# Quantising FFN weights between the steps of the cross attention, and loading them back by transposing DMAs

### What does this kernel compute?

```
x = x + xattn(layernorm(x), ctx, itok)
x = x + attn(layernorm(x))
x = x + ffn(layernorm(x))

def qlinear(qx, scale_x, scale, W, idx, out_idx):
    Wr = W[:, idx]
    w_scale = max(abs(Wr), axis=1) / 448        # one scale for each row of W
    qw = fp8(Wr / w_scale)
    y = qx * scale_x @ (qw * w_scale).T * scale # y[:, out_idx] for gate and up
t = silu(gate(x)) * up(x);  y = down(t)         # 512 -> 1408 -> 512
```

### What does the change do?

All quantising goes into the cross attention; the self attention loses its slots. There are now 15 pieces: 11 of 128 rows of gate and up, 4 of down. `QUANT` says which pieces are begun at three places of each tile, in each of the programs of DVE, ACT and POOL: after the copies of `kc` (ACT: after `qc`), after the copies of `qa` (ACT: after `qr`), and after softmax and the copies of `kn` (ACT: before the copies of `pt`). The rounding constant is now the scaled magnitude itself (ACT, `Abs`), so that a piece is: maxima and three tiny instructions on DVE, two scalings and `Abs` on ACT, two `scalar_tensor_tensor` on DVE. POOL adds nothing; it only issues the indirect DMAs. PE has no part in it. SP stores each piece to DRAM as bf16. When all is stored, SP loads `wq`, and when the cross attention has ended it loads all weights back with 19 transposing DMAs (4.33 MB) and the scales with three broadcasting ones. `wk`, `wv` and `wao` are loaded in the last tile. All indices come in one DMA (`di`, 1408 elements of 4 bytes) ahead of the first weights. The inner dimension of the FFN is cut into 11 blocks of 128, in chunks of 384, 384, 384 and 256 columns, so that the contraction of down takes 11 matmuls a tile and not 12, and the memsets of the padding go. SBUF is laid out by hand.

```diff
+NB = FI // P
+FCH = [(0, 3), (3, 3), (6, 3), (9, 2)]
+NPC = NB + D // P
+QUANT = [[(0, 1), (1, 1), (2, 1)], [(3, 1), (4, 1), (5, 2)], [(7, 1), (8, 1), (9, 2)], [(11, 1), (12, 1), (13, 3)]]
 def act_cross(ti):
...
+            act_quant(*QUANT[ti][0])
             for key, dst in (("qa", qa), ("qT", qr)):
...
+            act_quant(*QUANT[ti][1])
             for n in range(4):
...
+            act_quant(*QUANT[ti][2])
             for n in range(4):
                 ps = at["pT", ti, n]
...
+        def act_quant(first, count):
+            for p in range(first, min(first + count, NPC)):
...
+                A.wait_ge(s_wtop, p + 1)
...
+                for k in range(segs):
+                    act.inc(A.activation(w[:, k * n:(k + 1) * n], w[:, k * n:(k + 1) * n], ACT.Copy, scale=s[:, 4 + k:5 + k]))
+                A.wait_ge(act.sem, act.n)
+                A.activation(wm[:, 0:e], w[:, 0:e], ACT.Abs, scale=2.0 ** 20).then_inc(s_wmag, 1)
 def dve_cross(ti):
...
+            dve_quant(*QUANT[ti][0])
...
+            dve_quant(*QUANT[ti][1])
             for s in range(3):
                 ps = at["kr", ti, s]
...
+            dve_quant(*QUANT[ti][2])
             if ti:
                 dve_output_projection(ti - 1)
...
+        def dve_piece_top(p):
...
+            dve.inc(V.tensor_reduce(s[:, 0:segs], sv, AX.X, ALU.max, apply_absolute_value=True))
...
+        def dve_piece_out(p):
...
+            V.wait_ge(s_wmag, p + 1)
+            dve.inc(V.scalar_tensor_tensor(w[:, 0:e], wm[:, 0:e], 1.5 * 2.0 ** 14, w[:, 0:e], ALU.max, ALU.add))
+            V.wait_ge(dve.sem, dve.n)
+            if p:
+                V.wait_ge(put_wb, 16 * p)
+            V.scalar_tensor_tensor(wb[:, 0:e], wm[:, 0:e], 1.5 * 2.0 ** 14, w[:, 0:e], ALU.max, ALU.subtract).then_inc(s_wout, 1)
+        def dve_quant(first, count):
+            for k in range(first, first + count):
+                if k:
+                    dve_piece_out(k - 1)
+                if k < NPC:
+                    dve_piece_top(k)
 def vector_program():
-            V.memset(qwd[:].rearrange("p (i s o) -> p i s o", s=3, o=D)[FCH[2][1]:, :, 2, :], 0.0)
...
+        def pool_rows(p):
...
+            if p >= 2:
+                G.wait_ge(s_wout, p - 1)
...
+            G.indirect_dma_start(wr[p % 2][:, 0:2 * D], None, a["w_gu"],
+                                 bass.IndirectOffsetOnAxis(ap=di[:, p:p + 1], axis=0)).then_inc(ld_wr[p % 2], 16)
 def gpsimd_program():
+            pool_rows(0)
+            pool_rows(1)
             for ti in range(NT):
                 pool_cross(ti)
 def sync_program():
+            SP.dma_start(di[:], a["d_idx"].rearrange("(c p) -> p c", p=P)).then_inc(ld["di"], 16)
...
+            for p in range(12):
+                sp_piece(p)
...
+            SP.wait_ge(put_wb, 16 * NPC)
             SP.dma_start(wq[:].rearrange("p (k n) -> p k n", k=DC), a["Wq"].rearrange("(k p) n -> p k n", p=P)).then_inc(ld["wq"], 16)
...
             SP.wait_ge(*ot_at["xo", NT - 1].read)
...
+            for k in range(DC):
+                SP.dma_start_transpose(qwg[:, k * FI:(k + 1) * FI], qrows[:, k * P:(k + 1) * P]).then_inc(ld["qwg"], 16)
...
```

More of the change, by code:

```diff
@@ L90, in on_act, with chunk, __init__, put @@
     return i % 2 == 0
-def piece(p):
-    s = p % (len(FCH) + 1)
-    return (None, P) if s == len(FCH) else FCH[s]
+def chunk(i):
+    return FCH[i][0] * P, FCH[i][1] * P
+class Arena:
+    def __init__(self, nc, at):
+        self.nc, self.at = nc, at
+    def put(self, name, shape, dt=F32):
+        size = int(np.prod(shape[1:])) * (2 if dt == BF16 else 4)
+        t = self.nc.alloc_sbuf_tensor_at(name, shape, dt, offset=self.at)
+        self.at += (size + 31) // 32 * 32
+        return t
 def build(nc, a, out):
@@ L112, in build @@
         at, ot_at = banks.slots, obank.slots
[L115 to L127, removed]
@@ L134, in build @@
[L134 to L142, removed]
@@ L145, in build @@
[L145 to L170, removed]
@@ L178, in build @@
-        dgs = [sb(f"dg{i}", [P, P], F32, ss) for i in range(2)]
-        ss.close()
+        m = Arena(nc, (nc.sbuf_base + 31) // 32 * 32)
+        ident, identb = m.put("ident", [P, P]), m.put("identb", [P, P], BF16)
+        x1, tab = m.put("x1", [P, NT * D]), m.put("tab", [P, NT * P])
+        half, st = m.put("half", [P, 1]), m.put("st", [P, 12])
+        hN, hT = m.put("hN", [P, D]), m.put("hT", [P, D])
+        segi = m.put("segi", [P, NT], I32)
+        seg, beg, upos, bstart = (m.put(n, [P, NT]) for n in ("seg", "beg", "upos", "bstart"))
@@ new lines, in build @@
+        idxc, idxr, di = m.put("idxc", [P, NT], I32), m.put("idxr", [P, NT], I32), m.put("di", [P, NB], I32)
+        wsc = m.put("wsc", [P, 2 * NB + D // P])
+        wst = [m.put(f"wst{i}", [P, 6]) for i in range(2)]
+        at_rows = m.at
+        cg, rt = m.put("cg", [P, WIN * D]), m.put("rt", [P, WIN * 2 * R])
+        at_quant = m.at
+        wr = [m.put(f"wr{i}", [P, FI]) for i in range(2)]
+        wm, wb = m.put("wm", [P, FI], BF16), m.put("wb", [P, FI], BF16)
+        at_fold = m.at
@@ new lines, in build @@
+        g_lo, g_hi = m.put("g_lo", [P, H * KVC]), m.put("g_hi", [P, H * KVC])
+        at_vo = m.at
+        vo = m.put("vo", [P, H * D])
+        wqr_lo, wqr_hi = m.put("wqr_lo", [P, H * R]), m.put("wqr_hi", [P, H * R])
+        wdq, wkvc, wkr = m.put("wdq", [P, DC * QC]), m.put("wkvc", [P, DC * KVC]), m.put("wkr", [P, 2 * R])
+        pat, mtmp = m.put("pat", [P, 2 * GK]), m.put("mtmp", [P, 2 * GK])
+        msk, eg = m.put("msk", [P, GN], BF16), m.put("eg", [P, NG * P], BF16)
+        at_tiles = m.at
@@ new lines, in build @@
+        qc = m.put("qc", [P, 2 * P])
+        ct = [m.put(f"ct{i}", [P, DC * 3 * P]) for i in range(2)]
+        kc, kr = m.put("kc", [P, NG * GK + GN - GK]), m.put("kr", [P, NG * GK + GN - GK])
+        rtT, kn = m.put("rtT", [P, WIN * P]), m.put("kn", [P, NG * KVC])
+        pt = [m.put(f"pt{i}", [P, 4 * P]) for i in range(2)]
+        pr = [m.put(f"pr{i}", [P, 4 * GK]) for i in range(4)]
+        sm = [m.put(f"sm{i}", [P, 12]) for i in range(4)]
+        qa, qr, qn, oc = (m.put(n, [P, P * H]) for n in ("qa", "qr", "qn", "oc"))
@@ new lines, in build @@
+        ra, rb = m.put("ra", [P, 512]), m.put("rb", [P, 512])
+        assert m.at <= nc.sbuf_usable_end
+        m = Arena(nc, at_tiles)
+        wset = [dict(uq_lo=m.put(f"uq_lo{s}", [P, HG * HD]), uq_hi=m.put(f"uq_hi{s}", [QHI, HG * HD]),
+                     uk=m.put(f"uk{s}", [KVC, HG * HD]), uv=m.put(f"uv{s}", [KVC, HG * HD]),
+                     wo=m.put(f"wo{s}", [HD, HG * D])) for s in range(2)]
+        tw = [m.put(f"tw{i}", [P, 2 * P + QC]) for i in range(2)]
+        m = Arena(nc, at_rows)
@@ new lines, in build @@
+        wk, wv = m.put("wk", [P, DC * NKV * AD]), m.put("wv", [P, DC * NKV * AD])
+        assert m.at <= at_quant
+        m = Arena(nc, at_quant)
+        wq = m.put("wq", [P, DC * NH * AD])
+        assert m.at <= at_fold
+        m = Arena(nc, at_fold)
+        wao = m.put("wao", [P, 8 * D])
+        assert m.at <= at_vo
+        m = Arena(nc, at_vo)
+        qwg, qwu = m.put("qwg", [P, DC * FI], BF16), m.put("qwu", [P, DC * FI], BF16)
+        qwd = m.put("qwd", [P, NB * D], BF16)
+        wsg, wsu, wsd = m.put("wsg", [P, FI]), m.put("wsu", [P, FI]), m.put("wsd", [P, D])
@@ new lines, in build @@
+        assert m.at <= at_tiles
+        m = Arena(nc, at_tiles)
+        sn, kn2 = m.put("sn", [P, NH * 2 * AD]), m.put("kn2", [P, NKV * P])
+        sa, sbb = m.put("sa", [P, 512]), m.put("sbb", [P, 512])
+        qT, kT = m.put("qT", [P, NH * S]), m.put("kT", [P, NKV * S])
+        v1 = m.put("v1", [P, TPB * NKV * VW])
+        px = [m.put(f"px{i}", [P, 3 * REP * P]) for i in range(3)]
+        tri = m.put("tri", [P, P])
+        rden = [m.put(f"rden{i}", [P, 2 * REP]) for i in range(2)]
+        yn, yT = m.put("yn", [P, TPB * NH * AD]), m.put("yT", [P, NH * AD])
@@ new lines, in build @@
+            tops=m.put(f"tops_{u}", [P, NCH]), ts=m.put(f"ts_{u}", [P, 4]),
+            tq=[m.put(f"tq{i}_{u}", [P, FW], BF16) for i in range(NCH)],
+            tqT=[m.put(f"tqT{i}_{u}", [P, FW], BF16) for i in range(NCH)],
+            ot=m.put(f"ot_{u}", [P, D])) for u in range(TU)]
+        assert m.at <= nc.sbuf_usable_end
+        qrows = nc.dram_tensor("q_rows", (FI, 2 * D), BF16).ap()
+        qdown = nc.dram_tensor("q_down", (D, FI), BF16).ap()
+        scales = nc.dram_tensor("q_scales", (2 * NB + D // P, P), F32).ap()
@@ L370, in pe_weights_transposed @@
             ins.then_inc(ps.done[0], 1)
[L372 to L400, removed]
         def pe_project(b, t):
@@ L500, in pe_ffn @@
                 ins.then_inc(ps.done[0], 1)
-            for i in range(NT):
+            for i in range(NCH):
+                o, n = chunk(i)
                 for u, ti in enumerate(tis):
@@ L1133, in pool_cross @@
                 pool_gather(ti + 1)
+            pool_quant(*QUANT[ti][0])
             for n in range(2):
@@ L1205, in pool_ffn @@
```

(6 more changed lines are left out.)

350 lines of the change are left out of this document (124 added, 226 removed).

### What did one profiled run look like?

The page is one execution under the profiler, slowest core; times in us unless marked ns, Lnnn a source line. Parts: engine busy times, 40 slices in busy tenths (PEclk is TensorE's granted clock), DMA queues, the critical chain, the costliest instruction groups (busy, mean ns, idle before and its releaser), DMA issues.

```text
span 648.4 us, 7157 instructions
## 1 busy us (share of the span) xinstructions
PE 509.3 (79%) x2626; PEld 350.5 (54%) x2628; DVE 341.0 (53%) x654; ACT 195.0 (30%) x414; POOL 196.8 (30%) x164
## 2 busy tenths in 40 slices
PE   5999979989998999899688677979767884332805
PEld 2456777787878687876244456435445632211402
DVE  2355465351535243611247996136899515876594
ACT  1122223120322032210022677002467602522522
POOL 3002311210030002100055777033587503341540
PEclk9999998999998999999799888989999895758758
DMA  7895200400130000000830211020121000000000
GB/s 273 284 293 202 111 1 2 183 1 0 38 147 1 0 1 2 2 0 1 291 107 5 85 46 39 7 66 24 32 58 46 0 1 0 0 1 33 2 0 32
DMA packets 16193, 39.13 MB, mean 60 GB/s; under 512 B 3680, under 2 KB 5600, under 8 KB 15648
## 3 DMA queue, kind: packets, MB, share of 16 engines
q1 hardware_dynamic: 13408, 21.12, 9.7%
q0 software_dynamic: 2752, 17.56, 7.7%
HBM read 37.64 MB, written 1.05 MB: 60 GB/s over the span
## 4 chain that ended last, share of the span: by engine, by line
PE 54%; DVE 24%; issue 10%; POOL 7%; ACT 3%; DMA 1%; SPq 1%; DVEq 0%; POOLq 0%; ACTq 0%
PE ps L227 34%; PE psO L227 11%; DVE wb L919 4%; PE ps L263 2%; POOL sn L1127 2%; DVE g L902 2%; POOL wr L1162 2%; DVE wm L900 2%; PE ps L236 2%; DVE t L1018 2%; DVE wsc L892 1%; DVE tq L1072 1%; DVE wsc L896 1%; DVE qr L754 1%; DMA wo<-in_W_o 1%
## 5 line engine op out<-in xcount | busy, mean ns | idle before, releaser
L227 PE MATMUL psO<-vo,oc 128*128 128x512 f32 x128 | 56.1, 596 | 0.9 <-DVE oc L754 0.9
L1162 POOL TENSOR_TENSOR wr<-wr,wm 128x1024 f32<-128x1024 f32 (+2 forms) x16 | 40.9, 2557 | 31.5 <-DVE wm L902 31.4
L227 PEld LDWEIGHTS psO<-vo,oc 128*128 128x128 f32 x128 | 37.4, 295 | 17.3 <-issue 1.1
L1108 POOL TENSOR_TENSOR st<-st,half 128x1 f32<-128x1 f32 x12 | 6.7, 559 | 114.3 <-DVE st L763 114.3
L516 PE MATMUL ps<-identb,tq 128*128 128x128 bf16 (+1 forms) x48 | 5.3, 258 | 37.4 <-DVE tq L1072 37.4
L227 PE MATMUL ps<-v,px 128*128 128x96 f32 x192 | 26.2, 291 | 10.9 <-DVE yn L969 8.6
L227 PE MATMUL ps<-wq,hT 128*128 128x512 f32 x64 | 32.9, 673 | 1.4 <-ACT hT L548 1.4
L227 PE MATMUL ps<-ct,wkvc 128*128 128x384 f32 x96 | 33.0, 486 | 0.0
L227 PEld LDWEIGHTS ps<-v,px 128*128 128x128 f32 x192 | 24.4, 203 | 15.1 <-DVE yn L969 11.2
L919 DVE TENSOR_TENSOR wb<-wr,wm 128x1024 bf16<-128x1024 f32 (+2 forms) x16 | 27.9, 1746 | 6.8 <-POOL wr L1162 6.0
L227 PE MATMUL ps<-qT,kT 128*128 128x512 f32 (+1 forms) x64 | 29.1, 584 | 2.9 <-DVE yn L969 2.1
(11 more groups left out here) (206 smaller groups left out, 1264.6 us busy)
## 6 DMA issues: line engine op xcount, KB each, us to landing
wo<-in_W_o SPq DMA_DIRECT2D x4, 1024.0 KB, 6.5
wr<-in_w_down SPq DMA_DIRECT2D x4, 704.0 KB
wq<-in_Wq SPq DMA_DIRECT2D x1, 2048.0 KB
wao<-in_Wo SPq DMA_DIRECT2D x1, 2048.0 KB, 12.6
uq_lo<-in_W_uq SPq DMA_DIRECT2D x4, 256.0 KB, 5.1
uk<-in_W_uk SPq DMA_DIRECT2D x4, 256.0 KB, 5.2
uv<-in_W_uv SPq DMA_DIRECT2D x4, 256.0 KB, 9.6
x<-in_x SPq DMA_DIRECT2D x1, 1024.0 KB, 8.4
```

Of the source, the lines that this page charges most:

```text
L227: ins = T.matmul(o, l, rh, start=n == 0, stop=n == len(terms) - 1)
L1162: G.tensor_tensor(w, w, wm[0:n, 0:e], ALU.add).then_inc(s_wadded, 1)
```

### How fast was the old version?

| | us |
|---|---|
| median of three runs (653.0 to 655.05) | 654.76 |
| time of the profiled execution | 649.72 |
| span of its instructions on the core | 648.4 |

### What was expected?

PE was taken as nearly unbroken in the cross attention, with engines handing work over in the self attention. 649.7 - 58.8 - 1.9 + 17.5 + 14.3 + 2.3 + 10 = 633.1, plus 5.0 for the median: 638, range 621 to 656.

### Faster or slower?

Run time went down by 3.2%.

| | before | after |
|---|---|---|
| median of 4 runs each, us | 653.88 (650.59 to 655.05) | 632.38 (631.19 to 634.09) |
| profiled execution / its span, us | 649.72 / 648.4 | 631.56 / 630.2 |
| mean granted clock of TensorE | 0.916 | 0.892 |

The ratio is 0.9681, 95% interval 0.9636 to 0.9726: faster by 3.2%. The forecast was 638.0, range 621 to 656.

What follows compares the result with a forecast made beforehand.

Steps and rivals of the forecast that it cites:

- heads, both rows: Self attention: without pieces the eight heads close up to 24.1 us a row, saving 22.4 and 22.9.
- ahead of the scores, both rows: Self attention before the scores: PE's wait and piece matmuls go, saving 8.1 us in the first row, 5.4 in the second.
- FFN: FFN: one matmul of 0.465 us fewer on each of four tiles, 1.9 saved.
- second place: Cross tiles, after `qa`, before `kr` and `qr`: DVE's piece costs 4.1 us in three tiles, 5.2 in the last; 17.5.
- third place: Cross tiles, before the copies of `pt`: pieces delay the values and the last projection, costing 14.3 us.
- clock: Cross attention: half clock behind PE's pauses costs 1.7 us each, six counted: 10, bounds 0 and 20.
- start: Kernel start: `di` ahead of the first weights costs 1.5 us, POOL's two gathers before the first norm 0.8; 2.3.
- first place: Cross tiles, after `kc`: DVE's piece of 4.3 us falls in its idle time and costs 0.
- The clock did not hold: Rival, cross attention: the clock holds and pauses are shorter, so without the 10 us it is 628; chance 0.12.
- the transposing DMAs were not late: Rival, before the FFN: transposing DMAs are late; at 250 us the FFN waits 80, giving 718; chance 0.06.
- the heads closed up: Rival, self attention: heads do not close up, a new wait keeping each at 5 us, not 2.9: 672; chance 0.06.
- DVE does not pay twice: Rival, cross attention: DVE pays twice for piece ends, 2.44 us per instruction instead of 1.22: 671; chance 0.10.

Runs made afterwards that it cites:

- experiment 5: Changed kernel plus five unused 128x512 products on PE in its pause before each cross tile's scores: 621.22 us, ratio 0.9545 to the kernel before.
- Experiment 8: Kernel before the change, with its quantising instructions on ACT, DVE and POOL cut to 32 columns for each weight: 609.82 us, ratio 0.9364.
- experiment 2: Changed kernel with DVE's second place of each tile moved behind the copies of `qr`: 615.89 us, ratio 0.9412 to the kernel before.
- experiment 3: Changed kernel with ACT's last third-place piece behind the copies of `pt`, and DVE's last end behind those of `oc`: 616.23 us, ratio 0.9459.
- experiment 6: Changed kernel with late index load, second and third places moved behind the copies, and POOL's first two gathers before its norm wait: 591.25 us, ratio 0.9066.
- experiment 1: Changed kernel with the DMA of the 1408 indices issued after the four head groups' weights: 629.37 us, ratio 0.9628 to the kernel before.
- experiment 7: Changed kernel with all 19 transposing DMAs issued four times, the FFN waiting for the fourth round: 632.65 us, ratio 0.9706 to the kernel before.

### Why was the prediction right, step by step?

**The number.** The terms were summed to 16.6 us less than the profiled execution before; the profiled executions differ by 18.2 (649.72 to 631.56). To this the forecast added 5.0, by which the median of the kernel before lay above its profiled execution. In the changed kernel the median lies 0.8 above it. So of the 5.6 us between 638.0 and 632.38 some 4 come from that addition and not from the mechanism, and the errors of the terms, up to 2.7 us each, cancel in part.

| term, us | predicted | measured | from |
|---|---|---|---|
| heads, both rows | -45.3 | -46.9 | 46.5 and 47.0 to 23.2 and 23.3 |
| ahead of the scores, both rows | -13.5 | -12.7 | 8.5 and 4.1, from the last projection, and from the turned outputs, to the next scores |
| FFN | -1.9 | -1.6 | from the second row's turned outputs to the end |
| second place | +17.5 | +14.8 | start of scores less start of `qc`'s matmuls: 3.5, 3.4, 3.4, 4.6 |
| third place | +14.3 | +12.5 | experiment 5's marks, which have the clock behind the second place out: 5.6, 1.2, 1.2, 6.5, less 2.0 of clock in the last |
| clock | +10 | +10.9 | 8.9 by experiment 5, 2.0 at the end of the last tile |
| start | +2.3 | +4.7 | 3.4 `di`, 1.3 POOL |

The measured terms add up to -18.3; the span went from 648.4 to 630.2.

**What gives time back.** All terms are within 2 us. A head costs PE's scores and values, 2.9, once nothing else stands in its chain; the eight took 23.2 where 24.1 was forecast. Experiment 8 shows that this is mostly the length of instructions on DVE, ACT and POOL, which the sum had not needed to know. The FFN's term is near by luck. Of its 1.6, 0.7 lie ahead of the FFN's first matmul, where a memset of padding is gone that the step did not count; its row in the kernel before:

```profile
L1100 DVE MEMSET tqT<- 32x64 uint32 x8 | 0.6, 112 | 0.1
```

The first step of the FFN takes 0.9 less, and the second 47.7 as before. So the saved matmuls gave 0.9 at most and not 1.9.

**Second place: right mechanism, 2.7 too much.** The step counted 4.3 for a piece, the sum of its rows. On the timeline the next instruction begins before the row of the one before ends, so the piece takes 3.9 (219.40 to 223.30). And besides the gap of 0.24, `kr` lost small waits of its own (1.49 for 1.70). That leaves 3.4 a tile.

**Third place: right mechanism, 1.8 too much.** 5.6 for 5.9 in the first tile, 1.2 for 1.75 in the second and third, and in the last 6.5 for 4.9, of which 2.0 are clock. The three pieces there took 19.8 (313.0 to 332.8) where 20.0 was counted. Behind them the residual and the copies of `oc` took 5.2 and not 3.3, because three of the copies wait 0.65, 0.64 and 0.38 for PE's products. These start late (330.2), behind `pt`, and run at half clock. PE's first products in the last tile before and after, and a window of the changed kernel:

```profile
289.23 1.13 PE L227 MATMUL ps<-pt,kn 128*128 128x128 f32 x8 [0.34 <-ACT pt L548]
330.23 2.05 PE L260 MATMUL ps<-pt,kn 128*128 128x128 f32 x8 [4.79 <-ACT pt L548]
330.20:332.20 2.00, 1.97 (x9) 1.97 (x10) 1.97 (x2) 0.37 (x1) 0.00 (x0) 0.50 0.03 8
```

From the first product to the end of the last it takes 6.8 us and not 4.9; the difference of 2.0 is an estimate of what the clock costs here. It stands in the next term, which had a stretch for the last tile's end. Experiments 2 and 3 show that each place stands on the path, and 6 that the two do not share a cost.

**Clock.** From the first scores to the projection behind them, tiles two to four take 10.2, 11.9 and 10.2 in the kernel before, 13.0, 12.5 and 13.2 in the changed one, and 10.2, 10.2 and 11.9 with the filler. From the first scores on, the granted clock is 0.50 for 5.2, 5.9, 4.7 and 6.3 us behind the four pauses, which costs 2.2 to 3.0 each, not 1.7; and the third tile had lost 1.6 already in the kernel before, behind a wait of 1.73. With the 2.0 of the last tile's end this makes 10.9 for 10: fewer stretches than counted, each a longer one. This term varies between executions: in the profiles of experiments 1 and 7 the third tile took 15.7.

**Start: mis-sized.** 1.5 for `di` was drawn from 0.9 us for 533 small packets. The load itself lands in 2.8, and what it pushes back is the queue of all first weights: `wo` by 6 us. The step priced the transfer and not the loads queued behind it.

**Zeros.** The first place: PE has no new wait in that stretch, and the time from `qc` to the scores is explained by the second place alone. `wq` lands 9.0 us after its issue at 335.2, 13 us before it is wanted. The transposing DMAs cost nothing (experiment 7). The Trainium skill (Advanced Engine Details and Errata, X-Bar Transpose (TRN2)) has them as fast as regular DMAs. Here they are not: issued one after another by SP, 4.33 MB leave its queue in 31.1 us, 139 GB/s, while the plain load of `wq` has 2 MB in 9.0 us, 233 GB/s. The sum did not hang on it.

**Rivals.** The clock did not hold, the transposing DMAs were not late, and the heads closed up. DVE does not pay twice: the ends over 1024 columns at the second place take 1.20 to 1.23. But the rows of L919 had been read wrongly: a POOL instruction beside them is not the difference. The one with 2.44 ran beside the add of POOL's rotation, and the one with 1.22 was not undisturbed, for it ran beside POOL's mask product:

```profile
350.29 2.36 POOL L1127 TENSOR_TENSOR sn<-sa,sbb 128x1024 f32<-128x1024 f32 x1 [1.56 <-DVE sbb L776]
381.16 1.71 POOL L1179 TENSOR_TENSOR px<-px,tri 128x256 f32<-128x256 f32 x1
```

The mask product of the same size took 0.73 just before (L1178). There the delay fell on POOL. The price of 1.22 was right all the same.

### What carries over to other kernels?

An engine that is idle half of the time still has places where an instruction costs its full length: those ahead of a handoff for which another engine already waits. Before moving work to an idle engine, look for the place in its queue behind that handoff; here a few moved lines turned 43 us of cost into 1. Price a pause of PE twice, once as the pause and once as the half clock behind it, and price a small early DMA by the loads behind it.

### What was not expected of the hardware?

POOL's softmax product over 288 elements takes 0.67 alone and 2.15 in the first tile (2.55 in the last tile) where DVE's piece ends run beside it, and DVE's second end then takes 1.57 instead of 1.22:

```profile
109.94 1.57 DVE L874 SCALAR_TENSOR_TENSOR wb<-wm,wr 128x1024 bf16<-128x1024 bf16 x1
```

The Trainium skill (SBUF — State Buffer, Who interferes with whom) has a DVE instruction with two SBUF inputs contend with a POOL instruction that reads SBUF; the trace agrees, and the delay falls on POOL far more than on DVE.

Matmuls without use in a pause of 5 us made the kernel 8.9 us faster, with a granted clock of 1.00 behind the pause instead of 0.50 (experiment 5).
